# A graph attention layer on one core: the last group of edges in two halves

## The chip, the cores and the metric

The kernel runs on one core of a Trainium2 chip. The time is the device time of one execution in microseconds (us), the median of several runs. Group numbers and line numbers (L966) are those of the kernel before. The engines are named as in the profile: PE (matrix engine; PEld its weight loads), DVE (vector engine), ACT (scalar engine), POOL (GpSimd), SP (the engine that only issues DMAs here).

## The reference

One layer of a graph network with 6250 nodes of 128 features and 206250 edges, sorted by receiving node:

```python
w_ij = silu(edge_feats @ rad_W1 + rad_b1) @ rad_W2 + rad_b2
w_ij = w_ij + (silu(chi @ sph_W1 + sph_b1) @ sph_W2 + sph_b2)      # 8 heads of 16
q_i = (x @ Wq)[receivers]
k_j = (x @ Wk)[senders]
alpha = (q_i * w_ij * k_j).sum(axis=-1) / sqrt(16) * cutoffs       # one per head
v_j = (x @ Wv)[senders]
out = segment_sum(alpha * v_j, receivers) / 16
x = layernorm(x + out)
```

## The kernel before

Edges are worked in NE = 403 groups of 512, each as TG = 4 tiles of 128 edges, numbered 0 to 402. A prologue writes a table with the keys and values of all nodes (kvtab) and one with the queries to memory.

For each group POOL issues four indirect DMAs (L655), each of which gathers the key and value rows of 128 edges into a slot of kvt (14 slots, each with a semaphore m_kv); where a row plan (row_plan, L32) assigns the fourth tile to single-row DMAs of SP or ACT instead, POOL issues three. The plans' last groups are 399 and 401. PE computes the edge weights of the group into one of two banks (l2: L693, and L695 for the bias, which signals m_w) and the queries of its edges into bank QB (gq: L683, which signals m_q). DVE then works the group in five dependent passes:

1. t1 = weights * keys (L966), after m_kv and m_w;
2. t2 = queries * t1 (L979), after m_q;
3. alpha = sums of t2 over the 16 columns of each head (L981);
4. alpha times the cutoff (L993);
5. msg = alpha * values (L999), which signals m_msg.

PE scatters the messages of a group to a window of 32 nodes (scat: L708, then ACT or DVE copies the strips out, then fold_tiles: L732, which signals m_fold). DVE adds the folded window to accT (accumulate, L913); it needs m_fold of its group and m_acc of the addition before it, and where the group's number is a multiple of four it first loads four registers with window positions (L908).

In the main loop of DVE, group g's passes stand with the addition of group g - 3 between them: early in the group up to g = 400, between L981 and L993 for the last two groups. So the addition of group 399 stands inside group 402. Behind the loop follow the additions of groups 400 and 401, a reciprocal (L1011) for a late output chunk, and accumulate_whole for group 402 (L922).

The last group's messages take another way on PE: scat_whole (L721) multiplies the four tiles (two instructions each) straight into one bank, the first two tiles after m_half (the first half of the message pass, which L999 already does in two instructions for this group), the other two after m_msg. PE comes to it after the folds of groups 400 and 401. When accumulate_whole is done, PE centres the last output chunk (L758), ACT and DVE normalise it, and it is stored; a barrier ends the program. POOL, when its last gather is issued, moves on to updates of window tables (L1025 to L1032), waits for all gathers and resets its DMA semaphores.

Each engine takes its instructions in order; a wait holds everything behind it on that engine.

Of the kernel before, what the change touches and what calls it, by code (L numbers as in the profile page):

```python
# [19 lines left out]
def row_tiles(n_groups, rate, lag, taken):  # L20
    at, u = [], 0
    while True:
        g = -(-128 * (u + 1) // rate) + lag
        while g in taken:
            g += 1
        if g >= n_groups:
            return at
        at.append(g)
        u += 1
# [27 lines left out]
def gnn_program(nc, n_edges, xT, xN, srcT, dstT, dstB, dst0, cutT, rowS, rowA, ef, w1, b1, w2r, w2s, b2r, b2s, wq, wk, wv, cst, lim, out):  # L57
# [23 lines left out]

    KS, ES, DS, QS, HS, MS, OS, WS = 14, 3, 3, 6, 4, 4, 3, 6

    HX = min(7, NE, SE // TG, -(-NC // 4) - 2)
    at_x = [h * (-(-NC // 4) - 3) // max(HX - 1, 1) for h in range(HX)]

    at_s, at_a = row_plan(NE)
# [14 lines left out]

    def gathered(g):
        return KT if g in use_s or g in use_a else TG

    kvtab = nc.dram_tensor("kvtab", [NC * 128, 2 * D], f32, kind="Internal").ap()
    qtab = nc.dram_tensor("qtab", [NQ, NPART * D], bf16, kind="Internal").ap()
# [8 lines left out]
    with ctx:  # L116
# [3 lines left out]
        def sem(name):  # L120
            return nc.alloc_semaphore(name)
# [51 lines left out]

        first = sem("m_first")
        m_kv = [sem(f"m_kv{i}") for i in range(KS)]
        m_ef = [sem(f"m_ef{i}") for i in range(ES)]
        m_db = [sem(f"m_db{i}") for i in range(DS)]
        m_qw = [sem(f"m_qw{i}") for i in range(QS)]
# [3 lines left out]
            sem(f"m_{n}") for n in ("t1", "t2", "rd", "al", "msg", "sc", "acc", "up")]  # L182
        m_part, m_fold = sem("m_part"), sem("m_fold")
        m_cut = sem("m_cut")
        m_half = sem("m_half")
        m_sq, m_nw, m_y = sem("m_sq"), sem("m_nw"), sem("m_y")
        m_sd, m_rr = sem("m_sd"), sem("m_rr")
        f_t, f_sq, f_sd, f_rs, f_y = [sem(f"f_{n}") for n in ("t", "sq", "sd", "rs", "y")]
# [378 lines left out]
        with nc.Fori(0, passes):  # L567
# [81 lines left out]
            for g in range(HX, NE):  # L649
                if g == SE // TG:  # L650
                    pool.wait_ge(s_src2, 16)
                if g >= HX + KS:
                    pool.wait_ge(m_msg, g - KS + 1)
                for t in range(gathered(g)):
                    pool.indirect_dma_start(  # L655
                        kvt[:, (g - HX) % KS, t, :], None, kvtab,
                        bass.IndirectOffsetOnAxis(ap=srcS[:, g * TG + t:g * TG + t + 1], axis=0),
                    ).then_inc(m_kv[(g - HX) % KS], 16)


            def l1(p):
# [244 lines left out]
            def accumulate(g):  # L906
                if g % 4 == 0:
                    dve.load(dve_base, basei[0:1, g:g + 4])  # L908
                at = dve.snap(dve_base[g % 4], min_val=0, max_val=NQ - W)
                dve.wait_ge(m_fold, g + 1)  # L910
                if g >= 1:
                    dve.wait_ge(m_acc, g)
                dve.tensor_tensor(accT[:, bass.ds(at, W)], accT[:, bass.ds(at, W)], strips(g)[:, 2 * D:2 * D + W],  # L913
                                  ALU.add).then_inc(m_acc, 1)
# [10 lines left out]
            def tiles(t):  # L925
                return t.rearrange("p (t f) -> p t f", t=TG)

            def kv_rows(g):
                if g < HX:
                    return kvh[:, g * TG:(g + 1) * TG, :]  # L930
                return kvt[:, (g - HX) % KS, :, :]

            def kv_parts(g):
                rows = kv_rows(g)
                if g in use_s:
                    return (0, KT, rows[:, 0:KT, :]), (KT, TG, kvS[:, use_s[g] % 2:use_s[g] % 2 + 1, :])
                if g in use_a:
                    return (0, KT, rows[:, 0:KT, :]), (KT, TG, kvA[:, use_a[g] % 2:use_a[g] % 2 + 1, :])
                return ((0, TG, rows),)

            def halves(g):
                for a, b, kv in kv_parts(g):
                    for c in range(a, b, TG // 2):
                        e = min(b, c + TG // 2)
                        yield c, e, kv[:, c - a:e - a, :]

            def alpha(g):
                return WB[g % 2][:, 0:TG * H]

            def cut_alpha(g):  # L950
                return WB[g % 2][:, TG * H:2 * TG * H]
# [1 line left out]
            window_T(0)  # L953
            window_T(1)
            assert NE >= 4
            for g in range(NE):
                s = g % 2
                if g >= HX:
                    dve.wait_ge(m_kv[(g - HX) % KS], 16 * sum(gathered(i) for i in range(HX + (g - HX) % KS, g + 1, KS)))
# [35 lines left out]
                                  cutS[:, g * TG:(g + 1) * TG].rearrange("p (t a) -> p t a", a=1)  # L995
                                  .broadcast_to([128, TG, H]), ALU.mult).then_inc(m_al, 1)
                dve.wait_ge(m_al, g + 1)
                for a, b, kv in (halves(g) if g == NE - 1 else kv_parts(g)):
                    m = dve.tensor_tensor(msg[:, g % MS, a:b, :].rearrange("p t (h d) -> p t h d", h=H),  # L999
                                          kv[:, :, D:2 * D].rearrange("p t (h d) -> p t h d", h=H),  # L1000
                                          cut_alpha(g)[:, a * H:b * H].rearrange("p (t h a) -> p t h a", h=H, a=1)
                                          .broadcast_to([128, b - a, H, HD]), ALU.mult)
                    if g == NE - 1 and b == TG // 2:
                        m.then_inc(m_half, 1)
                m.then_inc(m_msg, 1)

            accumulate(NE - 3)
            accumulate(NE - 2)
            for c in late:
                dve.wait_ge(m_sd, 1)  # L1010
# [21 lines left out]
            pool.tensor_scalar(baseq[:, :], basep[0:1, :], float(QROW), None, ALU.mult).then_inc(m_up, 1)  # L1032
            pool.wait_ge(m_up, 4)
            for i in range(KS):
                pool.wait_ge(m_kv[i], 16 * sum(gathered(g) for g in range(HX + i, NE, KS)))
            pool.dma_reset(range(m_kv[0].num, m_kv[-1].num + 1))
            nc.all_engine_barrier(sems_to_clear=sems)
            sp.wait_ge(f_out, n_out)
            sp.sem_clear(f_out)
# [69 lines left out]
```

## Time and profile before

| what | us |
|---|---|
| median of 3 runs | 1977.52 |
| lowest, highest | 1976.56, 1978.62 |
| the profiled execution, its time | 1977.22 |
| its span in the trace | 1975.4 |
| busy in it: PE, DVE, POOL, ACT | 1705.2, 1572.5, 1489.7, 580.7 |

The span runs from the first to the last instruction of the trace; the time has in addition what lies around it, 1.8 us here. Times inside the trace are counted from the span's start. Group 402 begins on DVE at 1964.97, so all that the change touches lies in the last 12 us or so.

### The profile page before, as it was taken

Reading aid. Unit: us, or ns where it says so; the run is one execution under the profiler, and the core shown is the slowest. Engines: PE = TensorE matmul, PEld = TensorE weight load, DVE = VectorE, ACT = ScalarE, POOL = GpSimd, SP = SyncE. Lnnn points to the kernel's source line nnn. Section 1 sums busy time; section 2 is a strip of 40 time slices with the busy share of each in tenths; the row PEclk is TensorE's granted clock in tenths of the full one; section 3 lists DMA queues with packets and bytes.
Section 4 is the critical chain, followed back from the end, with each engine's and each line's share of the span. In section 5 each row is a group of like instructions: output and inputs, shape, how many; then the busy total and the mean of one; then the engine's idle time right before and its main releaser. Section 6 shows DMA issues by size and latency. Waiting matters only on the chain.

```text
span 1975.4 us, 56840 instructions
## 1 busy us (share of the span) xinstructions
PE 1705.2 (86%) x14511; PEld 1243.8 (63%) x14511; DVE 1572.5 (80%) x4324; ACT 580.7 (29%) x1030; POOL 1489.7 (75%) x1569
## 2 busy tenths in 40 slices
PE   8789888888888888988888888888888888889888
PEld 7566666666666666656666666666656656666665
DVE  5579888888888788888878878877778788778777
ACT  5323222222222222322322222222222222222223
POOL 7777777777777777777777777777777777777777
PEclk9899999999999999999999999989999899988998
DMA  9856556556565566566566565565565565656553
GB/s 338 264 165 171 167 162 173 164 164 173 155 173 171 160 172 169 159 172 173 155 172 169 159 171 168 162 172 172 158 172 162 163 171 157 171 155 175 160 166 108
DMA packets 191076, 339.02 MB, mean 172 GB/s; under 512 B 82990, under 2 KB 101023, under 8 KB 190751
## 3 DMA queue, kind: packets, MB, share of 16 engines
q0 software_dynamic: 74240, 202.21, 36.3%
q1 hardware_dynamic: 107440, 126.14, 22.2%
q10 hardware_dynamic: 9070, 7.02, 1.7%
q8 instruction: 119, 1.95, 0.4%
q14 instruction: 207, 1.69, 0.3%
HBM read 320.25 MB, written 14.95 MB: 170 GB/s over the span
## 4 chain that ended last, share of the span: by engine, by line
PE 42%; POOL 26%; issue 15%; DMA 7%; SPq 5%; DVE 4%; ACTq 1%; DVEq 1%; ACT 0%
POOL kvt L655 26%; PE bank L693 21%; PE bank L670 6%; PE bank L708 4%; DMA out<-partn 4%; PE bank L695 3%; SPq L582 3%; PE bank L732 3%; DMA kvt<-kvtab,srcS 3%; PE bank L683 2%; DVE t L966 1%; PE bank L302 1%; DVE accT L913 1%; SPq L576 1%; PE bank L428 1%
## 5 line engine op out<-in xcount | busy, mean ns | idle before, releaser
L655 POOL DMA_INDIRECT kvt<-kvtab,srcS x1528 | 1451.7, 950 | 469.9 <-issue 456.7
L770 ACT ACTIVATE hs<-bank,B 128x512 f32<-128x512 f32 x806 | 510.5, 684 | 1355.9 <-issue 748.4
L693 PE MATMUL bank<-W2r,hs 128*128 128x128 f32 x3224 | 497.2, 301 | 8.3 <-ACT hs L770 8.3
L693 PEld LDWEIGHTS bank<-W2r,hs 128*128 128x128 f32 x3224 | 421.9, 204 | 85.7 <-issue 73.3
L966 DVE TENSOR_TENSOR t<-bank,kvt 128x512 f32<-128x512 f32 (+1 forms) x396 | 265.5, 671 | 236.7 <-PE bank L695 147.1
L693 PE MATMUL bank<-W2s,hs 128*128 128x128 f32 x3224 | 451.2, 286 | 0.0
L693 PEld LDWEIGHTS bank<-W2s,hs 128*128 128x128 f32 x3224 | 419.9, 203 | 0.0
L708 PE MATMUL bank<-msg,oh 128*32 128x128 f32 x3216 | 178.5, 294 | 162.1 <-DVE accT L913 160.8
L979 DVE TENSOR_TENSOR t<-bank,t 128x512 f32<-128x512 f32 x403 | 274.8, 682 | 40.7 <-PE bank L683 35.5
L708 PEld LDWEIGHTS bank<-msg,oh 128*32 128x32 f32 x3216 | 70.8, 110 | 355.0 <-issue 329.1
L981 DVE TENSOR_REDUCE bank<-t 128x32 f32<-128x512 f32 x403 | 280.1, 695 | 13.9
L999 DVE TENSOR_TENSOR msg<-kvt,bank 128x512 f32<-128x512 f32 (+1 forms) x397 | 264.9, 667 | 13.5
L670 PE MATMUL bank<-eft,W 32*128 32x512 f32 x1612 | 254.3, 677 | 3.0 <-ACT kvh L468 2.4
L683 PE MATMUL bank<-qwt,ot 96*128 96x128 bf16 x1612 | 158.6, 221 | 75.1 <-issue 75.0
L683 PEld LDWEIGHTS bank<-qwt,ot 96*128 96x128 bf16 x1612 | 125.4, 115 | 81.7 <-issue 81.2
L732 PEld LDWEIGHTS bank<-cS,part 128*128 128x128 f32 x708 | 106.9, 190 | 83.5 <-issue 63.6
L695 PE MATMUL bank<-b2p,ones 3*128 3x512 bf16 x403 | 157.5, 391 | 0.0
L863 DVE TENSOR_SCALAR ot<-dbt,basep 96x512 bf16<-96x512 int16 x403 | 149.1, 370 | 9.1 <-DMA qtab<-qx 8.2
L732 PE MATMUL bank<-cS,part 128*128 128x32 f32 x708 | 146.4, 289 | 0.8 <-ACT part L813 0.5
L869 DVE TENSOR_TENSOR oh<-cS,rel 128x128 f32<-128x128 f32 x403 | 113.6, 282 | 0.0
L887 DVE COPY part<-bank 128x128 f32<-128x128 f32 x350 | 99.5, 284 | 10.6 <-PE bank L708 10.3
L670 PEld LDWEIGHTS bank<-eft,W 32*128 32x128 f32 x1612 | 72.1, 190 | 27.9 <-issue 4.9
(106 smaller groups left out, 703.8 us busy)
## 6 DMA issues: line engine op xcount, KB each, us to landing
kvA<-kvtab ACTq DMA_DIRECT2D x3968, 1.0 KB
eft<-in_ef SPq DMA_DIRECT2D x102, 512.0 KB, 7.5
kvS<-kvtab SPq DMA_DIRECT2D x3200, 1.0 KB
dbt<-dst SPq DMA_DIRECT2D x102, 384.0 KB, 6.4
kvt<-kvtab,srcS POOLq DMA_INDIRECT x1528
qwt<-qtab SPq DMA_DIRECT2D x403, 24.0 KB
kvtab<-kvt SPq DMA_DIRECT2D x24, 256.0 KB, 7.3
qtab<-qx SPq DMA_DIRECT2D x12, 384.0 KB, 5.0
```

Of the source, the lines that this page charges most:

```text
L655: pool.indirect_dma_start(kvt[:, (g - HX) % KS, t, :], None, kvtab, bass.IndirectOffsetOnAxis(ap=srcS[:, g * TG + t:g * TG + t + 1], axis= ...
L670: pe.matmul(HB[i][:, :], W1[32 * i:32 * i + 32, :], eft[32 * i:32 * i + 32, q % ES, p % 2, :], start=True, stop=True).then_inc(m_l1, 1)
L683: m = pe.matmul(QB[:, t * D:(t + 1) * D], ot[:, g % OS, t * 128:(t + 1) * 128], qwt[:, g % QS, :], start=True, stop=True)
L693: pe.matmul(WB[g % 2][:, t * D:(t + 1) * D], hs[:, g % HS, j, t * 128:(t + 1) * 128], w2[:, :], start=(j == 0 and t == 0), stop=False, ski ...
L695: pe.matmul(WB[g % 2][:, :], ones3[:, :], b2p[:, :], start=False, stop=True, skip_group_check=True).then_inc(m_w, 1)
L708: m = pe.matmul(strips(g)[32 * t:32 * t + W, 0:D], oh[:, g % WS, t, :], msg[:, g % MS, t, :], start=True, stop=True)
L732: pe.matmul(strips(g)[:, 2 * D:2 * D + W], parts(g), fold, start=True, stop=True).then_inc(m_fold, 1)
L770: act.activation(hs[:, g % HS, j, :], HB[i % 4][:, :], ACT.Silu, bias=B1[:, j:j + 1]).then_inc(m_si, 1)
L966: m = dve.tensor_tensor(t1[:, s, a:b, :], tiles(WB[s][:, :])[:, a:b, :], kv[:, :, 0:D], ALU.mult)
L979: dve.tensor_tensor(t2[:, :, :], tiles(QB[:, :]), t1[:, s, :, :], ALU.mult).then_inc(m_t2, 1)
L981: dve.tensor_reduce(alpha(g), t2[:, :, :].rearrange("p t (h d) -> p (t h) d", h=H), AX.X, ALU.add).then_inc(m_rd, 1)
L999: m = dve.tensor_tensor(msg[:, g % MS, a:b, :].rearrange("p t (h d) -> p t h d", h=H), kv[:, :, D:2 * D].rearrange("p t (h d) -> p t h d", ...
```

## The change

Group 402 leaves DVE's main loop and is worked behind it by a new function, half(g, a, b, n), which does the five passes on tiles a to b with a semaphore of its own (m_two) between them. The first half (tiles 0 and 1) waits for m_kv, which now counts two gathers for this group, and signals m_half after its messages. Then the additions of groups 399 and 400 follow, then a wait for the new semaphore m_kvz, which the gathers of tiles 2 and 3 signal, then the second half, which signals m_msg. The addition of group 401, the reciprocal and accumulate_whole follow as before. PE's and ACT's code is the same. POOL waits for m_kvz too before it resets its semaphores. The two planners and HX are limited so that group 402 takes all four of its tiles from kvt.

```diff
-        if g >= n_groups:
+        if g >= n_groups - 1:
...
-    HX = min(7, NE, SE // TG, -(-NC // 4) - 2)
+    HX = min(7, NE - 1, SE // TG, -(-NC // 4) - 2)
...
+    def landed(g):
+        return TG // 2 if g == NE - 1 else gathered(g)
...
-                for t in range(gathered(g)):
+                for t in range(landed(g)):
...
+            for t in range(TG // 2, TG):
+                col = (NE - 1) * TG + t
+                pool.indirect_dma_start(
+                    kvt[:, (NE - 1 - HX) % KS, t, :], None, kvtab,
+                    bass.IndirectOffsetOnAxis(ap=srcS[:, col:col + 1], axis=0),
+                ).then_inc(m_kvz, 16)
...
-            for g in range(NE):
+            for g in range(NE - 1):
...
-                for a, b, kv in (halves(g) if g == NE - 1 else kv_parts(g)):
+                for a, b, kv in kv_parts(g):
...
-                    if g == NE - 1 and b == TG // 2:
-                        m.then_inc(m_half, 1)
                 m.then_inc(m_msg, 1)
 
+            def half(g, a, b, n):
+                s, kv = g % 2, kv_rows(g)[:, a:b, :]
+                dve.tensor_tensor(t1[:, s, a:b, :], tiles(WB[s][:, :])[:, a:b, :], kv[:, :, 0:D],
+                                  ALU.mult).then_inc(m_two, 1)
+                dve.wait_ge(m_two, n + 1)
+                dve.wait_ge(m_q, g + 1)
+                dve.tensor_tensor(t2[:, a:b, :], tiles(QB[:, :])[:, a:b, :], t1[:, s, a:b, :],
+                                  ALU.mult).then_inc(m_two, 1)
+                dve.wait_ge(m_two, n + 2)
+                dve.tensor_reduce(alpha(g)[:, a * H:b * H], t2[:, a:b, :].rearrange("p t (h d) -> p (t h) d", h=H),
+                                  AX.X, ALU.add).then_inc(m_two, 1)
+                dve.wait_ge(m_two, n + 3)
...
+                dve.wait_ge(m_two, n + 4)
+                return dve.tensor_tensor(msg[:, g % MS, a:b, :].rearrange("p t (h d) -> p t h d", h=H),
...
+            g = NE - 1
+            dve.wait_ge(m_kv[(g - HX) % KS], 16 * sum(landed(i) for i in range(HX + (g - HX) % KS, g + 1, KS)))
+            dve.wait_ge(m_w, g + 1)
+            half(g, 0, TG // 2, 0).then_inc(m_half, 1)
+            accumulate(NE - 4)
             accumulate(NE - 3)
+            dve.wait_ge(m_kvz, 16 * (TG - TG // 2))
+            half(g, TG // 2, TG, 4).then_inc(m_msg, 1)
+
             accumulate(NE - 2)
...
+            pool.wait_ge(m_kvz, 16 * (TG - TG // 2))
+            pool.dma_reset(range(m_kv[0].num, m_kvz.num + 1))
```

## Rows read from the trace of the kernel before

**Rows 1.** The head of the page: busy us (share of the span), instructions.

```profile
span 1975.4 us, 56840 instructions
...
PE 1705.2 (86%) x14511; PEld 1243.8 (63%) x14511; DVE 1572.5 (80%) x4324; ACT 580.7 (29%) x1030; POOL 1489.7 (75%) x1569
```

**Rows 2.** The chain that ended last, its end: start us, us, what.

```profile
1967.86 1.93 PE bank L721 x8
...
1969.98 0.20 DVE accT L922
...
1970.23 0.81 PE bank L758 x2
```

**Rows 3.** Timeline of DVE: start us, us, instruction [idle before <-what ended it].

```profile
1963.10 0.28 DVE L999 TENSOR_TENSOR msg<-kvS,bank 128x128 f32<-128x128 f32 x1
1964.97 0.69 DVE L966 TENSOR_TENSOR t<-bank,kvt 128x512 f32<-128x512 f32 x1 [1.59 <-DMA kvt<-kvtab,srcS]
1965.69 0.69 DVE L979 TENSOR_TENSOR t<-bank,t 128x512 f32<-128x512 f32 x1
1966.42 0.69 DVE L981 TENSOR_REDUCE bank<-t 128x32 f32<-128x512 f32 x1
1967.02 0.18 DVE L913 TENSOR_TENSOR accT<-accT,bank 128x32 f32 x1
1967.15 0.20 DVE L993 TENSOR_TENSOR bank<-bank,cutS 128x32 f32<-128x32 f32 x1
1967.38 0.75 DVE L999 TENSOR_TENSOR msg<-kvt,bank 128x256 f32<-128x256 f32 x2
1968.05 0.18 DVE L913 TENSOR_TENSOR accT<-accT,bank 128x32 f32 x1
1968.43 0.19 DVE L913 TENSOR_TENSOR accT<-accT,bank 128x32 f32 x1 [0.20 <-DVE accT L913]
```

**Rows 4.** Groups by form, last 24 us, DVE: count | busy us, mean ns.

```profile
L999 DVE TENSOR_TENSOR msg<-kvt,bank 128x256 f32<-128x256 f32 x2 | 0.8, 418 | 0.0
```

**Rows 5.** Timeline of PE, the last groups; the last row is of 1968.95 onwards.

```profile
1962.99 0.38 PE L695 MATMUL bank<-b2p,ones 3*128 3x512 bf16 x1
...
1963.66 0.49 PE L712 MATMUL bank<-cS,accT 128*128 128x128 f32 x2
1963.99 0.39 PE L683 MATMUL bank<-qwt,ot 96*128 96x128 bf16 x4
...
1965.79 0.41 PE L732 MATMUL bank<-cS,part 128*128 128x32 f32 x2 [0.18 <-ACT part L813]
1966.57 0.41 PE L732 MATMUL bank<-cS,part 128*128 128x32 f32 x2 [0.37 <-ACT part L813]
...
1968.73 1.04 PE L721 MATMUL bank<-oh,msg 128*128 128x32 f32 x4
```

**Rows 6.** Stretches: length, busy PE, PEld, DVE, ACT, POOL, clock, DMA share, GB/s.

```profile
1923.40:1925.20 1.80, 0.04 (x1) 0.00 (x0) 0.88 (x3) 0.00 (x0) 1.25 (x2) 1.00 0.51 135
...
1926.00:1927.00 1.00, 1.00 (x10) 1.00 (x10) 1.00 (x3) 0.96 (x2) 0.69 (x2) 0.87 0.29 84
...
1967.60:1967.90 0.30, 0.04 (x1) 0.04 (x1) 0.30 (x2) 0.00 (x0) 0.30 (x1) 0.66 0.12 27
```

**Rows 7.** Timeline of POOL: the gathers of tiles 1 and 3 of group 402.

```profile
1959.27 0.96 POOL L655 DMA_INDIRECT kvt<-kvtab,srcS  x1 [0.30 <-issue]
...
1961.78 0.95 POOL L655 DMA_INDIRECT kvt<-kvtab,srcS  x1 [0.30 <-issue]
```

**Rows 8.** The chain that ended last, a gather of group 393.

```profile
1919.01 5.28 DMA kvt<-kvtab,srcS
```

**Rows 9.** Line L908, whole run, then 1930 to 1940: count, duration ns, first/last start.

```profile
L908 DVEq TENSOR_LOAD <-basei x101: 337/343/358, 91.0 to 1967.4; - x101
...
L908 DVEq TENSOR_LOAD <-basei x1: 345/345/345, 1935.7 to 1935.7; - x1
```

**Rows 10.** Timeline of DVE, the addition of group 392.

```profile
1936.67 0.19 DVE L913 TENSOR_TENSOR accT<-accT,bank 128x32 f32 x1 [0.31 <-issue]
```

More of the change, by code:

```diff
@@ L175, in gnn_program @@
         m_kv = [sem(f"m_kv{i}") for i in range(KS)]
+        m_kvz = sem("m_kvz")
         m_ef = [sem(f"m_ef{i}") for i in range(ES)]
@@ L184, in gnn_program @@
         m_cut = sem("m_cut")
-        m_half = sem("m_half")
+        m_half, m_two = sem("m_half"), sem("m_two")
         m_sq, m_nw, m_y = sem("m_sq"), sem("m_nw"), sem("m_y")
@@ L939, in kv_parts @@
                 return ((0, TG, rows),)
[L941 to L945, printed above, removed]
             def alpha(g):
@@ L1002, in gnn_program @@
                                           .broadcast_to([128, b - a, H, HD]), ALU.mult)
-                    if g == NE - 1 and b == TG // 2:
-                        m.then_inc(m_half, 1)
                 m.then_inc(m_msg, 1)
+            def half(g, a, b, n):
[10 more added lines that the diff above has]
+                dve.wait_ge(m_two, n + 3)
+                dve.tensor_tensor(cut_alpha(g)[:, a * H:b * H].rearrange("p (t h) -> p t h", h=H),
+                                  alpha(g)[:, a * H:b * H].rearrange("p (t h) -> p t h", h=H),
+                                  cutS[:, g * TG + a:g * TG + b].rearrange("p (t a) -> p t a", a=1)
+                                  .broadcast_to([128, b - a, H]), ALU.mult).then_inc(m_two, 1)
+                dve.wait_ge(m_two, n + 4)
+                return dve.tensor_tensor(msg[:, g % MS, a:b, :].rearrange("p t (h d) -> p t h d", h=H),
+                                         kv[:, :, D:2 * D].rearrange("p t (h d) -> p t h d", h=H),
+                                         cut_alpha(g)[:, a * H:b * H].rearrange("p (t h a) -> p t h a", h=H, a=1)
+                                         .broadcast_to([128, b - a, H, HD]), ALU.mult)
+            g = NE - 1
[3 more added lines that the diff above has]
+            accumulate(NE - 4)
             accumulate(NE - 3)
+            dve.wait_ge(m_kvz, 16 * (TG - TG // 2))
+            half(g, TG // 2, TG, 4).then_inc(m_msg, 1)
             accumulate(NE - 2)
@@ L1034, in gnn_program @@
             for i in range(KS):
-                pool.wait_ge(m_kv[i], 16 * sum(gathered(g) for g in range(HX + i, NE, KS)))
-            pool.dma_reset(range(m_kv[0].num, m_kv[-1].num + 1))
+                pool.wait_ge(m_kv[i], 16 * sum(landed(g) for g in range(HX + i, NE, KS)))
+            pool.wait_ge(m_kvz, 16 * (TG - TG // 2))
+            pool.dma_reset(range(m_kv[0].num, m_kvz.num + 1))
             nc.all_engine_barrier(sems_to_clear=sems)
```

## The prediction

> **What bounds the kernel now.** I read the head of the page first, then the chain of work that ended last from its end backwards, then each engine's timeline over the last 14 us. The head [rows 1] shows PE, DVE and POOL all busy most of the span; over 403 groups they take turns as the bound, and nothing before the last group is edited. (The two plans lose a group from their range, but their last entries, groups 399 and 401, lie below either limit; HX stays 7.) So only the tail counts, and there the chain [rows 2] runs: PE's eight matmuls of group 402 (scat_whole, L721), the DVE addition L922, PE's L758, then the norm of the last chunk and the barrier. From L922 on everything stands in single file, so the question is when the last L721 matmul ends: 1967.86 + 1.92, about 1969.79.
>
> What sets that? DVE's last passes [rows 3]: it is done with group 401 at 1963.10 + 0.28 = 1963.38, then idle 1.59 us until the gathers of group 402 have landed, and starts the four-tile product at 1964.97. Product, second product, reduction, cutoff and the two message halves follow at steps of 0.72, 0.73, 0.73 and 0.23 us; L721 starts 0.06 us after the first message half ends (1967.38 + 0.42, one half's price in [rows 4]). Those eight matmuls take 1.92 us; the last four alone 1.04 [rows 5]. [...]
>
> **The change part by part.** The most it can win is the idle 1.59 us of [rows 3], or 0.08% of the run.
>
> *The gathers.* Same four, same order, on POOL's queue; only the last two signal another semaphore. Tile 1's gather starts at 1959.27, tile 3's at 1961.78 [rows 7]. Tile 3's data let DVE go at 1964.97, so 3.19 us after its gather started. With the same lag tile 1 is there at 1962.46; the bounds are that and 1964.97 (if it comes no sooner than tile 3; the trace also has a lag of 5.28 us, 45 us earlier [rows 8]). I take 1962.46, since the row with 3.19 is of the same moments. Either way POOL's work and its end are not moved: the wait added in front of its reset asks for what landed long before.
>
> *The first half.* The data then no longer decide; DVE is free at 1963.38 and the weights are ready when L695 ends, 1962.99 + 0.38 = 1963.37 [rows 5]. With some 0.1 us for the semaphore, the first product starts at 1963.48. A two-tile pass takes 0.42 us [rows 4], so 0.45 from start to start with the 0.03 that separates passes in [rows 3]. Next late is the query bank: the second product needs L683, which ends at 1963.99 + 0.39 = 1964.38 [rows 5], so it starts at about 1964.49, not at 1963.93. That wait takes back half a microsecond of the gain. Reduction 1964.94, cutoff 1965.39 (I keep 0.23 to the next although it has half the columns; below that it gains at most some 0.1), message 1965.62 to 1966.04.
>
> *The two additions.* Group 399's ran between reduction and cutoff (1967.02), group 400's after the messages (1968.05) [rows 3]; both hid in DVE's stream. Now they stand between the halves, and the whole second half is queued behind their waits. Group 399's runs at about 1965.97. Group 400's has three conditions. Its fold on PE ends at 1965.79 + 0.41 = 1966.20 [rows 5]; plus 0.19 of sequencer work, as from the end of L721 (1969.79) to L922 (1969.98) in [rows 2], that allows 1966.40. The addition before it plus 0.38, the spacing of the pair at 1968.05 and 1968.43 in [rows 3], allows 1966.35. The third is its register load. It takes 0.34 us on DVE's sequencer [rows 9], which runs ahead of the engine: the last load began at 1967.4 [rows 9], with the first message pass (1967.38), and its addition came at 1968.05, 0.65 later. Now group 399's addition, with its 0.2 of sequencer work, stands between message pass and load; so the load begins at 1965.62 + 0.25 = 1965.87 and the addition comes at 1966.52. The bounds are 1966.40 (the load earlier, the fold decides) and 1966.87: at group 392 the load began at 1935.7 [rows 9] and its addition came at 1936.67, 0.97 to 1.0 later, with 0.31 us of idle DVE before it [rows 10]. I take 1966.52, from the row of the same moments.
>
> *The load once more.* The rows give this load 0.34 us. [...]
>
> *The second half.* Its data are there (1964.97 at the latest). From addition to next pass 0.13 (1967.02 to 1967.15 in [rows 3]): product 1966.65, second product 1967.10, reduction 1967.55, cutoff 1968.00, message 1968.23 to 1968.65. Before, the last message half ended at 1967.38 + 0.75 = 1968.13. So DVE ends 0.52 us **later** although it began 1.49 us earlier: 0.56 goes to the query bank, about 0.4 to waiting for group 400's load, the rest to a second set of short passes, each paying its fixed part again, and to the two additions, which lie on the path now.
>
> *PE.* [...] The last four start at 1968.65 + 0.06 = 1968.71 and, at 1.04, end at 1969.75. Before: 1969.79. The net gain is 0.04 us, or nothing: what the split buys is that only four matmuls, not eight, follow the message that PE waits for. Group 401's addition and the reciprocal of the late chunk shift by the same 0.52 as the last message and hide under PE's last matmuls; if that cover were gone, they would cost that 0.52.
>
> **Sum.** Profiled execution: 1977.22 us around a span of 1975.4; with 0.04 off, 1977.18. The median of the three runs is 1977.52, 0.30 above the profiled one, so 1977.5 for a median.
>
> **The rivals.**
> *The clock holds (faster, chance 0.2).* PE now works from 1966.98 to about 1967.6, where it idled before the clock fell. [...] Against it: at 1926 the clock fell too, after an idle stretch of 1.8 us and although PE was at work when it fell (1.00 busy at 0.87 of the clock [rows 6]); in the tail PE still idles from 1967.6 to 1968.7. [...]
>
> *The load is laid bare (slower, chance 0.28).* The sign turns where the second half's message ends after 1968.69, only 0.04 us later than in my sum. The place is the register load in front of group 400's addition: with the lag of group 392 ([rows 9], [rows 10]) that addition comes at 1966.87, 0.35 later than in the sum, and the last matmul ends at 1970.10, 0.31 later than before: 1977.8. For it: the load now stands alone between two short instructions, with no long pass over it. Against it: the lag of 0.65 at 1967.4, in the same stretch of the program.
>
> *The halves do not part (chance 0.08).* If tile 1's data land only with tile 3's, the first half starts at 1964.97 and its message at 1966.55; the load begins 0.25 later, group 400's addition comes at 1967.45, the second message ends at 1969.58, the last matmul at 1970.68: 0.89 slower, 1978.4. The lags of [rows 7] speak against it; only the long lag of [rows 8] speaks for it.
>
> **How the numbers follow.** The forecast has a chance of 0.38, the clock rival 0.2, the bare load 0.28, the unparted halves 0.08. I leave 0.06 for an effect outside the tail, which no row shows, half of it to either side. All worked-out cases lie between 0.75 below and 0.89 above before, inside 0.05%. A measurement of this kernel can tell about 0.2% (4 us) from no change, so same gets 0.94, faster 0.03 and slower 0.03. For the range, the extremes of the three runs, 1976.56 and 1978.62, take the outermost cases: 1975.8 to 1979.5. The run to run spread, not the cases, makes most of it.
>
> **What would show it.** In the profile after: the first product of group 402 right behind group 401's messages, with no DMA wait of 1.6 us; a wait of about half a microsecond for L683 in front of the second product; the additions of groups 399 and 400 at about 1966.0 and 1966.5, with the load between them; the last message about 0.5 us later than before; four matmuls of L721 from about 1967.0 and four from about 1968.7; the granted clock at 0.50 under the latter. Wrong would be: a DMA wait in front of the first half, a granted clock of 1.00 after 1968.7, or a last matmul over 0.1 us after the before kernel's. A time outside 0.2% would mean that something other than the tail moved.

## The result, and the profile after

| | before | after |
|---|---|---|
| median of the runs, us | 1977.44 (9 runs) | 1984.71 (9 runs) |
| lowest, highest | 1974.31, 1978.62 | 1982.33, 1985.60 |
| profiled execution, its time | 1977.22 | 1982.95 |
| its span | 1975.4 | 1981.3 |

After over before is 1.0036, with an interval of 1.0025 to 1.0046: some 7 us slower, where no change that can be measured was forecast (1977.5, between 1975.8 and 1979.5). Lines after the edit are shifted: the body's L966, L979, L981, L993, L999 are now L970, L983, L985, L997, L1003, and in half() L1011, L1015, L1018, L1021, L1026; L683, L695, L708, L721, L732, L758 are L693, L705, L718, L731, L742, L768; L913 and L922 are L923 and L932.

The tail first, since the forecast was made of it. The timeline of DVE in the kernel after (start us, us, instruction, idle before and what ended it):

```profile
1968.71 0.28 DVE L1003 TENSOR_TENSOR msg<-kvS,bank 128x128 f32<-128x128 f32 x1
1969.12 0.42 DVE L1011 TENSOR_TENSOR t<-bank,kvt 128x256 f32<-128x256 f32 x1
...
1970.12 0.42 DVE L1015 TENSOR_TENSOR t<-bank,t 128x256 f32<-128x256 f32 x1 [0.58 <-PE bank L693]
1970.58 0.43 DVE L1018 TENSOR_REDUCE bank<-t 128x16 f32<-128x256 f32 x1
1971.04 0.18 DVE L1021 TENSOR_TENSOR bank<-bank,cutS 128x16 f32<-128x16 f32 x1
1971.26 0.42 DVE L1026 TENSOR_TENSOR msg<-kvt,bank 128x256 f32<-128x256 f32 x1
...
1971.89 0.19 DVE L923 TENSOR_TENSOR accT<-accT,bank 128x32 f32 x1 [0.21 <-PE bank L742]
...
1972.54 0.19 DVE L923 TENSOR_TENSOR accT<-accT,bank 128x32 f32 x1 [0.46 <-DVE accT L923]
1972.65 0.42 DVE L1011 TENSOR_TENSOR t<-bank,kvt 128x256 f32<-128x256 f32 x1
...
1974.24 0.42 DVE L1026 TENSOR_TENSOR msg<-kvt,bank 128x256 f32<-128x256 f32 x1
...
1975.71 0.19 DVE L932 SCALAR_TENSOR_TENSOR accT<-bank,accT 128x32 f32 x1 [0.88 <-PE bank L731]
```

And PE's rows of the same timeline:

```profile
1968.63 0.39 PE L705 MATMUL bank<-b2p,ones 3*128 3x512 bf16 x1
...
1972.45 0.61 PE L731 MATMUL bank<-oh,msg 128*128 128x32 f32 x4
...
1974.71 0.78 PE L731 MATMUL bank<-oh,msg 128*128 128x32 f32 x4 [1.66 <-DVE msg L1026]
```

L705 of group 402 is the best mark: it is the last work of PE that the group's first product on DVE waits for, and nothing that PE or DVE does ahead of it was changed. It stands at 1968.63; before, L695 stood at 1962.99 [rows 5]. So **5.64 us are lost before the first changed instruction of DVE or PE**. From the mark to L932 it is 7.08 us, before 6.99 [rows 2, 5]: the tail has lost 0.09 in this pair of traces.

Where are the 5.64 lost? In no one place. The start of L981/L985 of a group, after minus before, is 0.1 us at group 0, 4.1 at 40, 9.4 at 160, 13.3 at 220, 2.7 at 300, 0.2 at 320, 5.6 at 401: the loop drifts, though its instructions and the order of its waits are the same. Two waits that have grown stand in the waits view (engine, what waits <- for what: us in total, times, longest; others have shrunk, so their growth is more than the time lost). Before:

```profile
PE bank L683 <- issue: 75.0, 63, 2.6
DVE t L979 <- PE bank L683: 35.5, 32, 2.0
```

After:

```profile
PE bank L693 <- issue: 101.5, 79, 3.3
DVE t L983 <- PE bank L693: 50.8, 45, 3.1
```

PE's query product (L683) needs a group's query rows (qwt), which SP fetches with one DMA a group (L591, after L595), between the single-row copies of keys and values (kvS) that it also issues. PE is idle before it for 26.5 us more, DVE before its second product for 15.3 more. The view says "issue", which means that it names no releaser, but the signals that the trace records for each semaphore do: all 63 of these waits of PE before, and all 79 after, end 0.09 us behind the last recorded of the sixteen signals of the group's query load. That one comes late by itself: fifteen land within 2.1 us of the load's issue (median, before and after), the last after 14.9 us before and 16.4 after. SP's own waits show the other end, before:

```profile
SPq L591 <- PE bank L683: 59.1, 50, 3.3
```

and after:

```profile
SPq L595 <- PE bank L693: 32.2, 41, 6.4
```

SP used to wait 59 us in all for PE to set a query slot free; now 32. It comes later to that wait. And its row copies (one line's instructions: count, duration ns min/median/max) read, before:

```profile
L582 SPq DMA_DIRECT2D kvS<-kvtab x3200: 227/228/2027, 75.8 to 1933.8; - x189
```

and after:

```profile
L586 SPq DMA_DIRECT2D kvS<-kvtab x3200: 227/228/2532, 75.6 to 1936.2; - x189
```

The median is the same 228 ns; it is the stalled ones that grew (156 took over 400 ns before, 209 after). Summed over all 3200 records of the trace, SP's issuing of these copies takes 853.0 us before (266.6 ns each) and 900.1 us after (281.3). In the experiments this **mean issue** is the number to watch. ACT's 3968 copies hardly show it: 253.6 ns each before, 255.5 after.

### The profile page after: what moved, and what is told of

It reads as the page before. It is cut to its first block, busy times and chain, and to the rows that moved or that the text cites. A ratio compares the mean times of both kernels' runs of the same rounds, so it can differ in the third digit from the quotient of the medians.

```text
span 1981.3 us, 56846 instructions
## 1 busy us (share of the span) xinstructions
PE 1710.5 (86%) x14511; PEld 1244.7 (63%) x14511; DVE 1572.8 (79%) x4328; ACT 579.9 (29%) x1030; POOL 1487.8 (75%) x1569
## 4 chain that ended last, share of the span: by engine, by line
PE 50%; POOL 13%; issue 13%; DMA 11%; SPq 7%; DVE 4%; DVEq 1%; ACTq 1%; ACT 0%
PE bank L703 25%; POOL kvt L659 13%; PE bank L680 7%; DMA out<-partn 6%; SPq L586 5%; PE bank L718 5%; PE bank L705 4%; PE bank L742 3%; DMA kvt<-kvtab,srcS 3%; PE bank L693 2%; DVE t L970 2%; PE bank L306 1%; SPq L580 1%; DVE accT L923 1%; DMA qwt<-qtab 1%
## 5 line engine op out<-in xcount | busy, mean ns | idle before, releaser
L970 DVE TENSOR_TENSOR t<-bank,kvt 128x512 f32<-128x512 f32 (+1 forms) x395 | 264.6, 670 | 214.7 <-PE bank L705 151.8
L983 DVE TENSOR_TENSOR t<-bank,t 128x512 f32<-128x512 f32 x402 | 274.2, 682 | 54.7 <-PE bank L693 50.8
L718 PE MATMUL bank<-msg,oh 128*32 128x128 f32 x3216 | 179.0, 295 | 132.9 <-DVE accT L923 129.1
L985 DVE TENSOR_REDUCE bank<-t 128x32 f32<-128x512 f32 x402 | 279.4, 695 | 13.8
L718 PEld LDWEIGHTS bank<-msg,oh 128*32 128x32 f32 x3216 | 70.8, 110 | 327.8 <-issue 302.6
L1003 DVE TENSOR_TENSOR msg<-kvt,bank 128x512 f32<-128x512 f32 (+1 forms) x395 | 264.2, 669 | 13.4
L680 PE MATMUL bank<-eft,W 32*128 32x512 f32 x1612 | 261.5, 683 | 3.0 <-ACT kvh L472 2.4
L693 PE MATMUL bank<-qwt,ot 96*128 96x128 bf16 x1612 | 159.3, 222 | 101.5 <-issue 101.5
L693 PEld LDWEIGHTS bank<-qwt,ot 96*128 96x128 bf16 x1612 | 124.6, 114 | 109.3 <-issue 108.9
L742 PEld LDWEIGHTS bank<-cS,part 128*128 128x128 f32 x708 | 106.7, 190 | 82.9 <-issue 63.5
L705 PE MATMUL bank<-b2p,ones 3*128 3x512 bf16 x403 | 157.1, 390 | 0.0
L742 PE MATMUL bank<-cS,part 128*128 128x32 f32 x708 | 146.2, 289 | 0.9 <-ACT part L823 0.5
```

Source lines behind the costliest of these rows:

```text
L680: pe.matmul(HB[i][:, :], W1[32 * i:32 * i + 32, :], eft[32 * i:32 * i + 32, q % ES, p % 2, :], start=True, stop=True).then_inc(m_l1, 1)
L693: m = pe.matmul(QB[:, t * D:(t + 1) * D], ot[:, g % OS, t * 128:(t + 1) * 128], qwt[:, g % QS, :], start=True, stop=True)
L705: pe.matmul(WB[g % 2][:, :], ones3[:, :], b2p[:, :], start=False, stop=True, skip_group_check=True).then_inc(m_w, 1)
L718: m = pe.matmul(strips(g)[32 * t:32 * t + W, 0:D], oh[:, g % WS, t, :], msg[:, g % MS, t, :], start=True, stop=True)
L742: pe.matmul(strips(g)[:, 2 * D:2 * D + W], parts(g), fold, start=True, stop=True).then_inc(m_fold, 1)
L970: m = dve.tensor_tensor(t1[:, s, a:b, :], tiles(WB[s][:, :])[:, a:b, :], kv[:, :, 0:D], ALU.mult)
```

## The experiments

Semaphores get their numbers in the order in which the kernel declares them. The DMA records of the trace carry the number that each copy signals: before, 156 and 157 for m_kvS (SP's copies), 158 and 159 for m_kvA (the 3968 copies of ACT). The change declares m_kvz and m_two ahead of these, so after it is 158/159 and 160/161. Every ratio below is to the kernel before on the same chip, whose median was 1976.6 to 1980.1 there.

### Is it real, and which part does it?

Four kernels. **e1** is the change again, unaltered. **e2** is the kernel before with two semaphores that nobody uses, declared where the change declares its own (its edit):

```diff
         m_kv = [sem(f"m_kv{i}") for i in range(KS)]
+        m_kvz = sem("m_kvz")
...
-        m_half = sem("m_half")
+        m_half, m_two = sem("m_half"), sem("m_two")
```

**e3** is the change with both declared behind all others, so that all others keep their numbers (it clears the two by themselves at its end). **e4** is the kernel before with four more reciprocals on DVE behind its loop, as many instructions as the change adds there (its edit):

```diff
+            for i in range(4):
+                dve.reciprocal(t1[:, 0, 0, i:i + 1], eps[:, :])
```

> The changed kernel once more, unaltered, on the chip of the other three, for a second trace. Both theories: 5 to 9 us slower than before (it was 7.3). Theory A (the numbers of the semaphores behind the new one, or some other fixed property of the changed program, slow the body) expects the lead or lag of each group in the body against before to run as in the first trace of the change; theory B (the body is sensitive to small shifts of its start, and a program ends up in one pattern or another) expects the two traces of the one kernel to differ by several us in mid-run.

> The kernel before, with two semaphores that nobody uses declared in the places of the two new ones, so that all later semaphores get the numbers that they have in the changed kernel; no instruction is added. Theory A in the form of semaphore numbers: 5 to 9 us slower than before, about 1984. If the numbers don't matter: within 2 us of before.

> The changed kernel with its two new semaphores declared last, so that the others keep the numbers of the kernel before; a second reset and two clears are added at the very end (under 1 us). Semaphore numbers as the cause: within 2 us of before. Another property of the change (the halves, the split gathers, the length of the vector engine's program) as the cause: still 5 to 9 us slower.

> The kernel before with four reciprocals of one column appended to the vector engine's program behind all its work (0.16 us each, under the scalar engine's last table load), so that its program is as long as the changed one's. If the length or the placement of the program is the cause: 5 us or more away from before. If not: within 2 us.

| | ratio [95%] | median us | mean issue ns |
|---|---|---|---|
| e1 | 1.0028 [1.0017, 1.0040] | 1985.85 | 280.7 |
| e2 | 1.0017 [1.0008, 1.0026] | 1982.86 | 289.2 |
| e3 | 1.0008 [0.9999, 1.0017] | 1980.46 | 264.3 |
| e4 | 1.0003 [0.9994, 1.0012] | 1980.74 | 264.0 |

The loss is real, and so is the shape of the drift (e1: 2.8 us at group 40, 8.2 at 160, 9.4 at 220, 4.0 at 300, 1.4 at 320, 10.3 at 401). Two unused semaphores alone cost 0.17%, some 3.4 us (e2), less than the 5 to 9 put down for it, and with the numbers kept most of the loss is gone (e3): its larger part comes from a renumbering, with no instruction changed. The reset and the two clears that e3 adds do not show: its time lies 1.67 us above its span, after's 1.65. Four more instructions, 0.34 us together in e4's trace, cost nothing that can be told (e4).

Theory A is borne out by these: the numbers alone cost 3.4 us in e2, and with them kept group 401 starts 1.3 us late on DVE (e3) against 5.6 in after. Theory B is not needed for that, but part of what it expects is there too: the lags of e1 and after rise and fall together (correlation 0.83 over 402 groups) and yet differ by up to 6.0 us, by 3.9 at group 220 and by 4.7 at 401. Why two executions of one kernel differ by so much in mid-run is not shown.

### Whose number is it?

**e5** leaves all numbers of the kernel before but those from the row copies on: two spare semaphores stand right before m_kvS. **e6** is the change with m_out declared behind m_kvS and m_kvA, which brings these back to 156 to 159, while the others stay shifted. **e7** is the kernel before with the two pairs swapped. **e8** is the change with two spares more: 160 to 163. The edit of e5:

```diff
         m_out = [sem(f"m_out{i}") for i in range(2)]
+        spare = [sem(f"m_spare{i}") for i in range(2)]
         m_kvS = [sem(f"m_kvS{i}") for i in range(2)]
```

> The kernel before with two unused semaphores declared just in front of m_kvS, so that of all semaphores of the main loop only the four of the single-row copies (m_kvS of SP, m_kvA of ACT) get the higher numbers that they have in the changed kernel. Theory (these four numbers make SP's row copies stall at issue): 2.5 to 6 us slower than before, and the row copies' issue line keeps SP longer, as in the run with all numbers shifted. Rival (other shifted numbers, or any shift at all): within 1.5 us of before.

> The changed kernel with m_out declared behind m_kvS and m_kvA, so that these four have the numbers of the kernel before, while all others stay shifted. Theory (the four numbers): within 1.5 us of before. Rival (other numbers or the change itself): still 4 to 8 us slower than before.

> The kernel before with m_kvS and m_kvA declared in the other order: SP's row copies have the numbers that they have in the changed kernel, ACT's have SP's; nothing else moves. If the numbers of SP's semaphores alone decide: 2.5 to 6 us slower. If it is where the four of them lie together (the same four numbers here as in the kernel before): within 1.5 us of before.

> The changed kernel with two more unused semaphores in front of m_kvS, so that the four lie at a multiple of four again, as in the kernel before, four numbers up. If what counts is how the four lie within an aligned four: within 2 us of before. If any number above the old ones is slow: 5 to 9 us slower.

| | kvS, kvA at | ratio [95%] | median us | mean issue ns |
|---|---|---|---|---|
| e5 | 158/159, 160/161 | 1.0016 [1.0007, 1.0025] | 1983.08 | 286.2 |
| e6 (changed) | 156/157, 158/159 | 1.0009 [1.0000, 1.0018] | 1981.10 | 265.1 |
| e7 | 158/159, 156/157 | 0.9999 [0.9990, 1.0008] | 1979.77 | 263.3 |
| e8 (changed) | 160/161, 162/163 | 1.0066 [1.0054, 1.0078] | 1992.57 | 292.2 |

It is the row copies' numbers: moved alone they give e2's loss (e5), moved back alone they take most of the change's loss away (e6). In what way they matter was not met by either case put down for e8: four numbers in one aligned block of four were not quick again, and e8, at 13 us by its ratio, was slower than the 5 to 9 us of the other case.

### A limit at 160, or a pattern?

If numbers from 160 on were slow, 220 should be slow and 128 quick. **e9** puts the row copies at 220 to 223 (and clears them by themselves at its end), **e10** at 128 to 131, **e11** at 100 to 103, each by moving the two declarations; **e12** has kvA at 158/159 and kvS at 160/161, e5 with the pairs swapped. The edit of e10:

```diff
-        m_l1, m_si, m_w, m_q, m_ot, m_oh = [
-            sem(f"m_{n}") for n in ("l1", "si", "w", "q", "ot", "oh")]
+        m_l1, m_si = sem("m_l1"), sem("m_si")
+        m_kvS = [sem(f"m_kvS{i}") for i in range(2)]
+        m_kvA = [sem(f"m_kvA{i}") for i in range(2)]
+        m_w, m_q, m_ot, m_oh = [sem(f"m_{n}") for n in ("w", "q", "ot", "oh")]
```

> The kernel before with m_kvS and m_kvA declared among the prologue's semaphores, so that they get numbers 220 to 223 (156 to 159 before, 160 to 163 in the run with two further spares on the changed kernel); the others of the main loop keep theirs; four clears are added behind the end. Theory T (a copy whose semaphore has a number of 160 or more is issued more slowly): 8 to 15 us slower than before, as in that run. Rival R (it depends on the number's place within 32, where 220 to 223 stand as 156 to 159 do): within 1.5 us of before.

> The kernel before with m_kvS and m_kvA declared right behind m_si, numbers 128 to 131; those between move up by four and stay below 160. Theory T: within 1.5 us of before. Rival R (place within 32: these stand as 160 to 163 do): 8 to 15 us slower.

> The kernel before with m_kvS and m_kvA declared right behind m_first, numbers 100 to 103; all others move up by four, m_out to 158 and 159. Theory T: within 1.5 us of before. Rival L (the lower the number, the cheaper): 3 us or more faster than before.

> The kernel before with two spare semaphores, then m_kvA at 158 and 159, then m_kvS at 160 and 161: the mirror of the run in which m_kvS lay at 158 and 159 and m_kvA at 160 and 161 (3 us slower). Theory T with SP's copies as the place where it counts: 5 to 10 us slower, and SP's issues longer than there. Theory T with ACT's copies as the place: within 1.5 us of before. If both count alike: 2 to 4.5 us slower.

| | kvS, kvA at | ratio [95%] | median us | mean issue ns |
|---|---|---|---|---|
| e9 | 220/221, 222/223 | 1.0000 [0.9991, 1.0009] | 1975.51 | 265.0 |
| e10 | 128/129, 130/131 | 1.0096 [1.0082, 1.0110] | 1994.58 | 293.1 |
| e11 | 100/101, 102/103 | 0.9996 [0.9987, 1.0005] | 1975.90 | 267.9 |
| e12 | 160/161, 158/159 | 1.0024 [1.0015, 1.0033] | 1980.39 | 287.2 |

The limit fell: 220 is quick, and 128 costs 18 us. In e12 SP's pair lies where ACT's lay in e5, and the loss is of the same order: both pairs count. The waits of e10 carry on the rows of before and after:

```profile
PE bank L683 <- issue: 136.8, 105, 3.0
DVE t L979 <- PE bank L683: 67.5, 62, 2.6
```

and SP's own wait for PE is almost gone, so it is PE that waits for the query rows now:

```profile
SPq L591 <- PE bank L683: 8.3, 22, 0.8
```

Quick so far: 100 to 103, 156 to 159, 220 to 223. Slow: 128 to 131, 160 to 163. Take a number's place as its remainder when divided by eight: the quick ones lie at places 4 to 7, the slow ones at 0 to 3.

### The places within eight

That makes a forecast for numbers not tried: **e13** at 132 to 135 quick, **e14** at 136 to 139 and **e15** at 144 to 147 slow. **e16** is the whole change with the row copies at 100 to 103. The edit of e13:

```diff
             sem(f"m_{n}") for n in ("l1", "si", "w", "q", "ot", "oh")]
+        m_kvS = [sem(f"m_kvS{i}") for i in range(2)]
+        m_kvA = [sem(f"m_kvA{i}") for i in range(2)]
         m_t1, m_t2, m_rd, m_al, m_msg, m_sc, m_acc, m_up = [
```

> The kernel before with m_kvS and m_kvA at 132 to 135, four above the slow place 128 to 131, with the same neighbours moved. If the place within 8, 16 or 32 decides (4 to 7 in each, as in the quick runs at 100 to 103): within 1.5 us of before. If it is the neighbourhood (what was declared around them, or which other semaphores moved): 8 us or more slower.

> The kernel before with m_kvS and m_kvA at 136 to 139: place 0 to 3 within 8, but 8 to 11 within 16 and within 32. If the place within 8 decides: 10 to 20 us slower, as at 128. If that within 16 or 32: not settled by the earlier runs, and either is possible; quick (within 1.5 us) excludes 8.

> The kernel before with m_kvS and m_kvA at 144 to 147: place 0 to 3 within 16, 16 to 19 within 32. If the place within 8 or 16 decides: 10 to 20 us slower. If only that within 32: within 1.5 us, unless 16 to 19 are slow for themselves.

> The changed kernel with m_kvS and m_kvA at 100 to 103, a quick place of the kernel before. If the numbers are the whole cause: within 2 us of before. If the change costs something of its own in the body: 3 us or more slower.

| | kvS, kvA at | ratio [95%] | median us | mean issue ns |
|---|---|---|---|---|
| e13 | 132/133, 134/135 | 1.0002 [0.9993, 1.0011] | 1976.97 | 262.6 |
| e14 | 136/137, 138/139 | 1.0093 [1.0077, 1.0108] | 1994.00 | 292.3 |
| e15 | 144/145, 146/147 | 1.0078 [1.0064, 1.0092] | 1992.64 | 294.6 |
| e16 (changed) | 100/101, 102/103 | 1.0010 [1.0001, 1.0019] | 1978.52 | 265.3 |

All three came as the pattern says; 132 and 136 are four apart and 17 us. PE's idle time before L683 sorts the kernels in the same way: 53.1 to 84.3 us with all four in places 4 to 7 (the ends are e17 and e18, below), 99.3 to 113.4 with two of four in places 0 to 3, 136.3 to 146.6 with all four there.

The trace holds the price itself. Where copies land close together, the signals of one semaphore follow each other at a fixed step, the most frequent between 165 and 195 ns. It goes by the place alone, and is the same to 1 ns in all 20 traces, for every number tried and for either engine's copies:

| place within eight | 0 | 1 | 2 | 3 | 4 | 5 | 6 | 7 |
|---|---|---|---|---|---|---|---|---|
| step between signals, ns | 185 | 183 | 181 | 180 | 178 | 177 | 175 | 174 |

So it is no switch between quick and slow halves: each place up takes 1 to 2 ns off the step. Over all copies e10's numbers add some 45 us to before's by these steps, of which 18 show in the time.

### Do the other DMAs' semaphores count too?

They signal in another way than the row copies. The trace of before records 15.0 signals a gather and 14.8 a query load, of sixteen each, and 81 to 87% of them come less than 165 ns behind the one ahead on their semaphore; it records 1.9 a row copy, and 20 to 30% of these come so close.

**e17** has every semaphore that a DMA signals in the main loop at places 4 to 7 and those of the engines at 0 to 3; **e18** has the row copies at 100 to 103 and the other DMAs' at places 0 to 3. Both by a written list of names in place of the declarations (POOL resets its DMA semaphores in four instructions instead of one).

```diff
+        order = """kv0 kv1 kv2 kv3 l1 si w q kv4 kv5 kv6 kv7 ot oh t1 t2 ...
+        at = {n: sem(f"m_{n}") for n in order}
```

> The kernel before with the semaphores of the main loop declared in another order: all 32 that DMAs signal (gathers, features, destinations, query rows, output, row copies) at places 4 to 7 within 8, the 28 that engines signal at places 0 to 3; three more resets at the very end. If the place matters for every DMA's semaphore: 1 to 4 us faster than before (six of the 14 gather semaphores and four of the six query ones lie at 0 to 3 there; their signals are spread over 16 DMA engines, those of the single-row copies are not). If it matters for the single-row copies alone: within 1.5 us of before.

> The kernel before with the four semaphores of the single-row copies at places 4 to 7 (100 to 103), as quick as ever, and all other DMA semaphores of the main loop at places 0 to 3, the engines' at 4 to 7. If the place matters for every DMA's semaphore: 1 to 5 us slower than before, and 2 us or more slower than the run with all of them at 4 to 7. If for the single-row copies alone: within 1.5 us of before.

e17: 0.9999 [0.9990, 1.0008], 1976.41 us, mean issue 256.8 ns. e18: 1.0006 [0.9997, 1.0015], 1978.95 us, mean issue 277.6 ns. Neither can be told from before, but they can be told from each other: e18 is 2.1 us slower on average (95% interval about 0.8 to 3.4, 11 runs each on one chip), it has the longest wait before L683 of all kernels with the row copies in quick places and e17 the shortest of all, and the last signal of a query load comes 16.3 us after its issue (median) against 13.3. So the other DMAs' semaphores (1528 gathers, 403 query loads and fewer of the rest) seem to count for some 2 us. That it is theirs and not the engines', which changed places with them, is not shown. With e9 and e11, e17 is as fast as the kernel before; none beats it beyond its interval.

### What remains: the tail after all

With the row copies in quick places the change still stands at 1.0008, 1.0009 and 1.0010 (e3, e6, e16), some 1.6 to 2.0 us, though only e16's interval lies wholly above 1. The traces of all these kernels show the tail 14 times in the order of before and six times in that of the change. Measured from the mark (L695, last time) to the end of the span, which is read to 0.1 us:

| row copies | order of before | order of the change |
|---|---|---|
| places 4 to 7 | 12.41 (before), 11.90 (e7), 10.79 (e9), 11.51 (e11), 11.61 (e13), 11.96 (e17), 11.19 (e18) | 13.01 (e3), 12.93 (e6), 12.69 (e16) |
| some or all in places 0 to 3 | 10.65 (e2), 10.47 (e5), 10.27 (e10), 10.63 (e12), 10.43 (e14), 10.44 (e15) | 12.67 (after), 12.75 (e1), 12.98 (e8) |

(e4, with its four extra instructions, has 11.27.) **The profiled execution of before has the longest tail of its order.** Against the mean of the first row, 11.62, the changed order's 12.88 is 1.26 us longer; in the second row it is 10.48 against 12.80, 2.32 longer. The longest tail of the old order, 12.41, is shorter than the shortest of the changed one, 12.67. So the tail accounts for most of the rest, if not for all of it.

Why shorter elsewhere? In e5 (DVE and PE, as above):

```profile
1969.03 0.38 PE L696 MATMUL bank<-b2p,ones 3*128 3x512 bf16 x1
...
1969.52 0.69 DVE L967 TENSOR_TENSOR t<-bank,kvt 128x512 f32<-128x512 f32 x1
...
1972.21 0.75 DVE L1000 TENSOR_TENSOR msg<-kvt,bank 128x256 f32<-128x256 f32 x2
...
1972.84 1.06 PE L722 MATMUL bank<-oh,msg 128*128 128x32 f32 x8
```

The gathers of group 402 have landed in time: the four-tile product starts 0.49 after the mark, not 1.98 as in [rows 3], with no idle time for data to win. That is so in 8 of the 14 traces of this order, in all six with slow places and in e11 and e18; in the other six, before, e4, e7, e9, e13 and e17, it starts 1.23 to 1.98 after the mark, behind a wait of 0.86 to 1.59 us, before being the latest. So of the eight traces with quick places six have the wait. In e5 the last message ends 3.93 after the mark; in the changed order, 6.03 (1974.24 + 0.42 - 1968.63). And PE's eight matmuls have the clock at 1.00 here, in this view by stretch (length, busy PE, PEld, DVE, ACT, POOL, clock, DMA share, GB/s) of e5:

```profile
1972.84:1973.90 1.06, 1.06 (x10) 0.95 (x9) 0.48 (x4) 0.35 (x1) 0.67 (x2) 1.00 0.03 8
```

where after has, ahead of and under its last four:

```profile
1973.10:1974.60 1.50, 0.00 (x0) 0.00 (x0) 1.40 (x5) 0.00 (x0) 1.50 (x2) 1.00 0.00 0
1974.70:1975.70 1.00, 0.78 (x4) 0.65 (x4) 0.13 (x2) 0.40 (x1) 0.00 (x0) 0.67 0.00 0
```

PE idles 1.5 us while DVE does the second half, and then the clock falls. Four matmuls at 0.78 to 1.06 us (0.87 in e16, 1.06 in e3 and e6) take about as long as the eight do in eight traces of the old order, 1.06 to 1.26. The other six traces of the old order, all with quick places, took 1.88 to 1.92 for the eight. Waiting for data does not decide it: e11 and e18 have no wait and the slow clock, and e9 has a wait (its first product starts 1.53 after the mark) and the eight matmuls in 1.08; its tail is 10.79, 1.6 shorter than that of before, where the eight took 1.92.

## Why the prediction was wrong, point by point

**"Nothing before the last group is edited ... So only the tail counts."** This is the step that failed. In the parts it is the line on the gathers: "only the last two signal another semaphore", which costed the new semaphores at nothing. Their own waits and signals show little: with the numbers kept (e3) the change stands at 1.0008, some 1.6 us, and e3's tail of 13.01 is 1.4 of that above the mean of the old order with quick places, 11.62. Their declaration moved every number behind them. Two of the row copies' four numbers went from places 6 and 7 of a block of eight to places 0 and 1, and that costs 3.2 to 3.4 us (e2, e5, by their ratios) of the 5.5 to 7.1 (e1, after). The chance of 0.06 for "an effect outside the tail, which no row shows" was the only room for it, and the range had none. These 3.2 to 3.4 us are net: the old order's tail is 1.1 us shorter in slow places (10.48 against 11.62), so the loop itself loses some 4.4, by the tails of these traces.

**The idle 1.59 us as what the change can win.** This was read from one execution, whose tail is the longest of 14: the longest wait for data, and the slow clock under all eight matmuls. The sum was nearly right about that one, but the time is taken over many. The old order is quicker wherever the data come sooner (11.51 in e11, 11.19 in e18) or the clock holds (10.79 in e9, 11.27 in e4); the changed order has little use for either, since its two additions and its second round of five passes are there in all six traces (tails of 12.67 to 13.01). So it is 1.3 us longer than the mean with quick places. This step has the second share of the loss. The gathers' lag of 5.28 [rows 8] against 3.19 [rows 7] said that the wait varies; it was used to doubt the gain, not to ask how the kernel before fares when the wait is short.

**The first half.** Right, nearly to the hundredth. Counted from the mark: first product forecast at 0.49, measured 0.49 with no DMA wait, 0.10 us behind the end of L705; second product 1.50, measured 1.49, with 0.58 of idle time for L693; message 2.63, measured 2.63.

**The two additions.** Here the second rival's time came. Group 399's was forecast at 2.98 and came at 3.26; group 400's, forecast at 3.53, came at 3.91, where the rival had 3.88. But it did not come by that rival's lag of 0.97 to 1.0, so the match is luck. The load's line of the kernel after (count, duration ns, first and last start):

```profile
L918 DVEq TENSOR_LOAD <-basei x101: 339/343/429, 93.6 to 1971.9; - x101
```

The load did not get longer, and from its start to the addition it is 0.6 us, about the 0.65 of the forecast. What was wrong is where it starts: 3.3 after the mark, not 2.88, because it stands behind group 399's addition, which was late. Group 399's addition is said to wait 0.21 us for the fold L742, but in e5 the same addition began 0.03 us after the start of that fold. What holds it is open. Group 401's addition shows what program order costs: the last fold ends at 1972.61 (1972.20 + 0.41), the addition comes at 1974.58, behind the whole second half.

**PE.** The last four matmuls, forecast at 5.72 for 1.04, came at 6.08. They took 0.78 in the trace of after, at a granted clock of 0.67, but 1.06 in e3, e6 and e8. With 1.06, L932 comes 7.36 after the mark, 0.37 later than in the profiled execution of before: the bare-load rival's 0.31, not the forecast's gain of 0.04. So even among the tail cases the likeliest was not the one that came. In the profiled execution of before the granted clock was 0.50 over all eight matmuls, 1.92 us from 1967.86, and over L758. In after the first four ran from 3.82 to 4.43 after the mark at 1.00, off the path, since the last four began 1.65 later. Under those it fell, so the clock rival held in part, for a stretch of the four. Its 0.75 below before, the lower end of the worked-out cases, is a term that no run shows: in the six traces of the changed order the last four took 0.78 to 1.06 us and the chunk's last matmuls (L768) 0.79 to 0.80. The halves parted, as forecast.

**The sum** was small against what it left out: 0.04 us forecast, -0.09 measured in the two traces, about -1.3 over many of them with quick places, and -4.4 in the loop from the numbers; these two make 5.7, against the 5.5 to 7.1 that e1 and after lost.

**What stays open.** Why a signal's step depends on the place. How the step reaches the loop is in part argued: in e5 SP's copies lie at places 6 and 7 and ACT's at 0 and 1, yet SP's mean issue rises from 266.6 to 286.2 ns and ACT's only from 253.6 to 255.6, so the two engines' copies share something behind the issue. A queue that serves the copies of both would fit: the last of a query load's sixteen signals comes 12.8 us (before) to 14.9 us (e10) behind the one ahead of it, by the medians, as if it stood behind copies, and PE waits for it. That queue itself is not shown. Nor is it shown why e8, with four slow numbers, loses less than e10, e14 and e15.

## What to carry to other kernels

Two unused semaphores, declared ahead of others, made this kernel 3.4 us slower (e2), and the change with its two declared last lost 1.6 us where it had lost 5.5 to 7.1 (e3 against e1 and after). So declare a new one behind those that exist, and compare the numbers of the semaphores that thousands of small DMAs signal before and after an edit; here numbers at places 4 to 7 within eight were the quick ones, and places 0 to 3 cost up to 18 us (e10). Where the loop's time moves under an edit of the tail, take the difference of one instruction's start, group by group, before reading the tail at all. And before a wait seen in one trace is counted as something to win, look at whether it is there in other executions, and what else varies in them: here, with quick places, it was there in 6 of 8, but its length went from 0.86 to 1.59 us and the clock under the last matmuls changed too.

## What was not expected of the hardware

**The number of a semaphore has a price.** 7168 single-row DMAs of 1 KB, signalling four semaphores, make the kernel 15 to 19 us slower (1.0078 to 1.0096; 1.0066 with the change in it) when these lie at places 0 to 3 of a block of eight than at places 4 to 7, with the same instructions in the same order. Signals of copies that land close together follow each other at 174 ns at place 7 and at 185 ns at place 0, with the places between in order.

**The clock fell in one tail and not in another with the same work.** In e11 the last groups run as in e5, from the mark on to within some 0.05 us up to the message passes; PE's busy share agrees in each stretch of 2 us from 8 us before the mark to 4 us behind it. In e11:

```profile
1964.49:1966.49 2.00, 1.45 (x21) 1.07 (x21) 1.93 (x7) 1.02 (x5) 0.83 (x1) 0.89 0.04 12
1966.49:1968.49 2.00, 1.91 (x9) 1.78 (x9) 0.29 (x3) 0.40 (x1) 1.71 (x2) 0.50 0.03 10
```

and in e5:

```profile
1971.03:1973.03 2.00, 1.45 (x23) 1.07 (x22) 1.93 (x7) 1.02 (x5) 0.00 (x0) 1.00 0.05 12
1973.03:1975.03 2.00, 1.54 (x10) 1.26 (x9) 0.48 (x4) 0.40 (x1) 1.71 (x2) 0.73 0.10 29
```

The eight matmuls take 1.89 us in the one, at a granted clock of 0.50, and 1.06 in the other, at 1.00. The activity just before does not tell the two apart, so the clock of this kernel's tail can't be read off one trace.
